# VectorE counts the second half of the last tiles and sums the flag's columns; SP waits for the usual stores behind its branch

**Trace summary.** How to read it: one execution, slowest core, us unless ns; L and a number is a source line. 1 busy time by engine, 2 the same in 40 slices (tenths; PEclk the granted TensorE clock), 3 DMA queues, 4 the chain that set the end, 5 groups by cost and what they waited for, 6 DMA issues and landing times.

```text
span 275.5 us, 2719 instructions
## 1 busy us (share of the span) xinstructions
PE 214.9 (78%) x894; PEld 151.5 (55%) x894; DVE 222.2 (81%) x132; ACT 225.6 (82%) x272; POOL 117.5 (43%) x83
## 2 busy tenths in 40 slices
PE   0529889799988777878886887787688788698995
PEld 0416566576756555556664654554555555466752
DVE  2776876888798898878978978978987987999973
ACT  0648998999987788889868868868877887899984
POOL 0446667685414109257224134134045041083934
PEclk9977999999999999999999999999999999999999
DMA  7999999999999999999999999999999999999996
GB/s 257 436 412 431 419 424 414 427 425 426 421 425 425 421 426 421 422 426 427 421 432 422 426 423 424 423 426 430 418 426 428 421 431 425 407 420 415 410 396 231
DMA packets 15710, 113.92 MB, mean 413 GB/s; under 512 B 2000, under 2 KB 3280, under 8 KB 9168
## 3 DMA queue, kind: packets, MB, share of 16 engines
q1 hardware_dynamic: 11088, 106.96, 92.6%
q10 hardware_dynamic: 4608, 6.79, 6.7%
HBM read 110.85 MB, written 2.88 MB: 413 GB/s over the span
## 4 chain that ended last, share of the span: by engine, by line
DMA 71%; issue 13%; ACT 10%; PE 3%; POOLq 1%; POOL 1%; ACTq 1%; DVE 0%; SPq 0%
DMA x_ring<-in_x_dram 62%; DMA whole<-in_w_dram 8%; ACT is_set L380 7%; PE sums L518 2%; ACT turned L391 1%; ACT whole L372 1%; POOLq L197 1%; POOL is_one L498 1%; ACT results L396 1%; ACT L372 0%; ACTq L366 0%; ACT turned L440 0%; PE sums L573 0%; DVE is_one L614 0%; ACT odd_flag L443 0%
## 5 line engine op out<-in xcount | busy, mean ns | idle before, releaser
L614 DVE TENSOR_SCALAR_CACHE_REDUCE is_one<-x_ring 128x4096 uint8<-128x4096 f32 (+2 forms) x58 | 218.4, 3776 | 45.7 <-DMA x_ring<-in_x_dram 44.5
L380 ACT ACTIVATE is_set<-x_ring 128x2048 fp32r<-128x2048 uint32 (+2 forms) x106 | 190.1, 1796 | 32.1 <-DMA x_ring<-in_x_dram 31.7
L518 PE MATMUL sums<-is_set,low 128*128 128x512 f32 x396 | 133.0, 417 | 57.2 <-ACT is_set L380 42.5
L518 PE MATMUL sums<-is_set,high 128*128 128x512 f32 x396 | 125.2, 397 | 0.0
L518 PEld LDWEIGHTS sums<-is_set,low 128*128 128x128 f32 x396 | 68.3, 191 | 97.4 <-ACT is_set L380 42.7
L474 POOL CAST high<-whole 128x1024 fp32r<-128x1024 f32 (+5 forms) x31 | 27.1, 875 | 141.1 <-ACT whole L372 141.1
L518 PEld LDWEIGHTS sums<-is_set,high 128*128 128x128 f32 x396 | 75.5, 191 | 17.4
L476 POOL TENSOR_TENSOR low<-whole,high 128x1024 fp32r<-128x1024 f32 (+5 forms) x31 | 60.8, 1960 | 2.5
L372 ACT ACTIVATE whole<-whole 128x512 f32<-128x512 f32 (+5 forms) x31 | 16.5, 536 | 7.0 <-DMA whole<-in_w_dram 6.9
L380 ACT ACTIVATION_READ_ACCUMULATOR is_set<-x_ring 128x1 f32 x106 | 19.8, 186 | 0.0
L487 POOL TENSOR_TENSOR total<-total,turned 128x1024 f32<-128x1024 f32 x8 | 19.2, 2399 | 0.0
(11 more groups left out here) (38 smaller groups left out, 14.7 us busy)
## 6 DMA issues: line engine op xcount, KB each, us to landing
x_ring<-in_x_dram SPq DMA_DIRECT2D x42, 2048.0 KB, 21.3
x_ring<-in_x_dram SPq DMA_DIRECT2D x9, 1024.0 KB, 19.1
x_ring<-in_x_dram SPq DMA_DIRECT2D x11, 512.0 KB, 17.8
whole<-in_w_dram ACTq DMA_DIRECT2D x21, 256.0 KB, 9.7
out_dram<-results SPq DMA_DIRECT2D x9, 256.0 KB, 9.1
x_ring<-in_x_dram SPq DMA_DIRECT2D x4, 256.0 KB, 14.3
whole<-in_w_dram ACTq DMA_DIRECT2D x2, 192.0 KB, 7.2
whole<-in_w_dram ACTq DMA_DIRECT2D x4, 64.0 KB, 8.8
```

What stands on the lines that cost most here:

```text
L380: nc.scalar.activation(is_set[chunk.k % SETS][:, 0:length], in_ring(chunk.place, length).bitcast(U32), ACT.Sign, accum_out=set_counts[:, c ...
L518: last = nc.tensor.matmul(sums[:, summing(n, half), :], w, x[:, at:at + HALF], start=first, stop=False, skip_group_check=True)
L614: nc.vector.tensor_scalar(is_one[c % 2][:, 0:length], in_ring(at, length), 1.0, None, ALU.is_equal, ALU.add, accum_out=one_counts[:, c:c + ...
```

**Timings so far.**

| What | Before |
|---|---|
| median time | 277.24 us |
| profiled execution: own time, span | 277.28 us, 275.5 us |
| granted TensorE clock, mean share | 0.988 |
| DMA, mean over the span | 413 GB/s |
| busy: TensorE, VectorE, ScalarE, GpSimd | 214.9, 222.2, 225.6, 117.5 us |
| chain that ended last: x loads | 62% of the span |
| last x load landed (chain of waits) | 267.04 us |
| GpSimd's marks of FINAL (L498) | 2, mean 2775 ns |
| flag loaded by SP, VectorE, TensorE | 467, 540, 485 ns, all from 273.8 us |
| drain at the end: TensorE, SP, VectorE | 274.9, 275.1, 275.2 us |

**Task.**

```python
embs = [jnp.dot(x, w) for x, w in zip(xs, ws)]
emb_sum = embs[0]
q_emb = jnp.dot(xs[0] ** 2, ws[0] ** 2)
for i in range(1, len(xs)):
    emb_sum = emb_sum + embs[i]
    q_emb = q_emb + jnp.dot(xs[i] ** 2, ws[i] ** 2)
fm_ans = 0.5 * (emb_sum ** 2 - q_emb)
return jnp.concatenate([fm_ans] + embs, axis=-1)
```

**Change tried.** VectorE counts the second half of FINAL as it counts all tiles before it, in a column of its own of `one_counts`, and GpSimd marks only the first half. TensorE sums two pieces of marks and not four, and transposes half 0 of the last table's sums between the two halves of `total`. The sum over the flag's columns and the copy to an integer pass from ScalarE to VectorE. SP waits for the usual stores behind its branch on the flag.

```diff
@@ SP
             odd = sp.value_load(odd_flag[0:1, 0:1], min_val=0, max_val=FLAG_MAX)
-            sp.wait_ge(stored, 16 * (NT + 2))
             with sp.If(odd != 0):
...
+            sp.wait_ge(stored, 16 * (NT + 2))
@@ ScalarE
-            act.wait_ge(odd_summed, 1)
-            nc.scalar.activation(flag_terms, sums[0:1, summing(NT - 2, 0), :], ACT.Copy,
-                                 accum_out=flag_sum[:, :]).then_inc(flag_added, 1)
-            act.wait_ge(flag_added, 1)
-            nc.scalar.activation(odd_flag[:, :], flag_sum[:, :], ACT.Copy).then_inc(flag_ready, 1)
@@ GpSimd
-            for half in range(2):
-
-                for load in FINAL.loads[2 * half:2 * half + 2]:
-                    pool.wait_ge(x_landed[load.land], 16 * (load.turn + 1))
-
-                pool.wait_ge(ones_counted, NCOUNTS - 1)
-                nc.gpsimd.tensor_scalar(last_ones[:, half * BATCH:(half + 1) * BATCH],
-                                        in_ring(FINAL.at + half * BATCH, BATCH), 1.0, None, ALU.is_equal
-                                        ).then_inc(masked, 1)
+
+            for load in FINAL.loads[:2]:
+                pool.wait_ge(x_landed[load.land], 16 * (load.turn + 1))
+
+            pool.wait_ge(ones_counted, NCOUNTS - 1)
+            nc.gpsimd.tensor_scalar(last_ones[:, 0:BATCH], in_ring(FINAL.at, BATCH), 1.0, None, ALU.is_equal
+                                    ).then_inc(masked, 1)
@@ TensorE
             n = NT - 1
+            pe.wait_ge(emb_copied, n - 1)
             for half, blocks in enumerate(halves):
                 pe.wait_ge(added, n + half + 1)
...
                 last.then_inc(total_turned, 1)
-            pe.wait_ge(emb_copied, n - 1)
-            for half, blocks in enumerate(halves):
                 pe.wait_ge(sums_copied, n + half + 1)
                 last = turn(n, blocks)
             last.then_inc(sums_turned, 1)
 
             flag = sums[0:1, summing(NT - 2, 0), :]
-            for i in range(4):
-                pe.wait_ge(masked, i // 2 + 1)
+            pe.wait_ge(masked, 1)
+            for i in range(2):
                 nc.tensor.matmul(flag, minus_ones[:, :], last_ones[:, i * HALF:(i + 1) * HALF], start=i == 0,
                                  stop=False, skip_group_check=True)
@@ VectorE
-            def count_ones(at, length, c):
+            def count_ones(at, length, c, to=0):
...
-                    is_one[c % 2][:, 0:length], in_ring(at, length), 1.0, None, ALU.is_equal, ALU.add,
+                    is_one[c % 2][:, to:to + length], in_ring(at, length), 1.0, None, ALU.is_equal, ALU.add,
...
+            for load in FINAL.loads[2:]:
+                dve.wait_ge(x_landed[load.land], 16 * (load.turn + 1))
+
+            count_ones(FINAL.at + BATCH, BATCH, NCOUNTS, 2 * BATCH)
...
-                    dve.wait_ge(ones_counted, NCOUNTS)
+                    dve.wait_ge(ones_counted, NCOUNTS + 1)
...
+            dve.wait_ge(odd_summed, 1)
+            nc.vector.tensor_reduce(flag_sum[:, :], sums[0:1, summing(NT - 2, 0), :], mybir.AxisListType.X, ALU.add
+                                    ).then_inc(flag_added, 1)
+            dve.wait_ge(flag_added, 1)
+            nc.vector.tensor_copy(odd_flag[:, :], flag_sum[:, :]).then_inc(flag_ready, 1)
             dve.wait_ge(flag_ready, 1)
```

More of the change, by code:

```diff
@@ L211, in rec_kernel @@
         is_one = [sb(f"is_one{i}", [P, LOAD * BATCH], U8) for i in range(2)]
-        one_counts = sb("one_counts", [P, NCOUNTS], F32)
+        one_counts = sb("one_counts", [P, NCOUNTS + 1], F32)
         set_counts = sb("set_counts", [P, NCHUNKS + 1], F32)
@@ L301, in rec_kernel @@
         last_ones = is_one[NCOUNTS % 2][:, :].bitcast(BF16)
-        flag_terms = turned[(NT - 1) % 2][0:1, 0:HALF]
         pieces = results[:, 0, :, :].rearrange("p b d -> p (b d)")[:, 0:6 * D].rearrange(
```

**Predicted.** The stream of x bounds the kernel until its last load lands; the change acts on the tail of about 8 us behind it. Terms -0.85 - 0.2 + 0.1 sum to -0.95 us; the forecast was 276.35 us, range 275.9 to 276.95.

**Effect.** About level: a run takes 0.27% less time than it did.

The changed kernel takes 276.46 us (median of 9 executions, 276.29 to 276.78); the kernel before takes 277.24 (9, 277.10 to 277.45). The ratio is 0.9973, 95% interval 0.9963 to 0.9983: 0.78 us faster. The forecast was 276.35 in 275.9 to 276.95.

The account below looks back on a forecast made before the run.

Parts of the forecast that it names:

- The products of the flag come 0.85 us earlier: TensorE at the tail: without GpSimd's second piece, the remaining two products start near 271.3, bringing the flag forward 0.85 us.
- VectorE sums 0.2 us faster than ScalarE: Flag sum at the tail: VectorE's reduction of 512 columns and copy take about 0.7 us against ScalarE's 0.92.
- The extra count makes the additions 0.2 us late, of which 0.1 reaches the transposes: VectorE after the last load: counting 1,024 more columns takes 1.2 us, delaying its first addition; costs 0.1 us.
- The strongest way to a slower kernel: VectorE's count at half rate beside GpSimd's pass, 2.3 us: additions over 1 us late, about 277.9 us; slower overall 0.05.
- The end follows the flag by the time it took before: Closing instructions: no term for changed flag loads; VectorE's drain stood 1.5 us behind the flag; end forecast near 274.6.
- Moving SP's wait is worth little: SP's branch at the end: little gain by itself, as VectorE's branch was as late; keeps the store from cutting the gain.

**Why the prediction was right, and what it had wrong.**

The main cause of the gain is that the flag on which the branches hang no longer waits for GpSimd's second pass over the last tiles, nor for ScalarE, which stood behind it: the flag was ready 1.08 us earlier. The prediction read the first from the profile: GpSimd's two passes took 5.52 us and ended at 272.07, while TensorE was free from 271.3 on. The changed kernel took 276.46 us against 277.24, a ratio of 0.9973 (0.9963 to 0.9983), where 276.35 was forecast: a gain of 0.78 us for one of 0.89. The terms of the forecast add up to 0.95 us, which would be 276.29; the 0.06 us between the two had no term.

Step by step:

- *The products of the flag come 0.85 us earlier.* Right in the mechanism, and a little more came of it. Counted from the start of ScalarE's last sign pass, the last pair started at 5.00 us before and at 4.05 after, 0.95 earlier. With only the count moved to VectorE it was at 4.13, so the count and GpSimd's shorter work bring 0.87, and TensorE's new order 0.08 to 0.12.
- *VectorE sums 0.2 us faster than ScalarE.* This term was mis-sized. The forecast had 0.7 us for VectorE's reduction and its copy, and they took 0.85, where ScalarE took 0.92. With only the sum moved to VectorE, the flag was ready 0.06 us earlier and the time was 277.25 us against 277.31, no difference that can be measured. But for the flag the move was worth more in company: with the count alone moved, the products ended at 271.71 and ScalarE, copying the last embedding and issuing its store, began the sum only at 272.17; with count and sum both moved, it began at once, and the flag was ready at 5.73 us behind the sign pass, not 6.18. What the move brings the flag, 0.45 us, comes from VectorE being free, not from its being faster. In the kernel's time it shows as less, 276.56 us against 277.20 where the count alone had 276.85 against 277.31, since the loads of the flag grew with it (below); that difference is within the intervals. The prediction took 0.85 us for the count by itself; that alone gave the flag 0.44 and the time 0.46 (276.85 us against 277.31).
- *The extra count makes the additions 0.2 us late, of which 0.1 reaches the transposes.* The count was sized rightly, 1.22 us for an estimate of 1.2, also beside GpSimd's pass, which kept its 2.78 us. It made the first addition 0.12 us late, but the second started at 2.11 us behind the sign pass as before at 2.12, and with the count alone the flag's products began 4.13 us behind it where the first pair of before began at 4.15. Nothing reached the transposes. The strongest way to a slower kernel, a count at half rate, therefore didn't come about. Its price of 277.9 us was too high by the forecast's own rows: additions 1.2 us late put the last store at 273.2, its landing at 275.3 and the end at 275.8 us of the span, or some 277.6 for the kernel, an estimate. By the Trainium skill (SBUF — State Buffer, "SBUF: two separate sides") VectorE and GpSimd block one another only when VectorE's operation uses the pair of ports that they share, as in a two-port mode or, against a GpSimd operation that reads SBUF, with two inputs from SBUF. The trace shows no such block: the count took 1.22 us beside GpSimd, just over half of the 2.29 us for 2,048 columns.
- *The end follows the flag by the time it took before.* This was in the sum unsaid, and it failed. From the flag's write to the end of the span it took 1.76 us before and 2.04 after, since the three loads of the flag, 467 to 540 ns before, took 737 to 829. Earlier by a microsecond, they now fall among the last stores, which move until 273.6 us. Without the last two stores the same loads took 468 and 542 ns; with the flag written by VectorE but loaded behind the stores, 467 and 545. So stores in flight made the growth, and it took back 0.28 us of 1.08. Only the sum also came out below its forecast, by 0.13 us; the products were 0.2 us better than the 0.75 net of the delay that was forecast for them. So the range was hit with misses of both signs that nearly cancel, and that part of the closeness is luck; the growth of the loads is why the gain fell short of 0.89.
- *Moving SP's wait is worth little.* Right: with the wait put back ahead of the branch and all else as changed, the kernel took 276.58 us, a ratio of 0.9973 like that of the whole change, and SP's drain came at 274.6 where VectorE's stood at 274.5. The last store landed some 2.2 us behind its issue at 271.84, near 274.04, only 0.3 us later than SP would have begun its branch.

The sum by the traces: 0.95 us from earlier products, 0.07 from the shorter way from products to flag, 0.06 from an earlier landing in the profiled execution, less 0.28 for the loads, makes the 0.8 us by which the span shrank. How the parts divide between the sum on VectorE and the new order is shown by the traces alone; the times of those kernels differ by less than their intervals.

**What to carry to other kernels.**

When a value that ends the program hangs on one engine, look at who is next to hold it: the reader of the result may stand idle today only because the holder is slower, and taking away one holder alone shows the other (here 0.46 us of 0.78). A small piece of work at the tail goes to the engine that is free at that moment, not to the one with the shorter instruction. And an instruction that is brought forward is to be priced among what moves at its new place: a load of a flag beside the last stores isn't the load behind them.

**What the runs showed of the hardware that was not expected.**

A register load of one word from SBUF took longer while stores from SBUF were moving: 463 to 545 ns in every kernel that loaded it behind the stores, in their last 0.3 us or without them; 726 to 829 ns in the three kernels that loaded it 0.7 us or more before their end (the changed kernel, the same with SP's wait put back, and the one with count and sum moved but TensorE's order as before). In these three VectorE's load ended at 273.5 us whether it had started at 272.7 or 272.8, about where the stores ended. That the load waits for the packets ahead of it would explain this, but it doesn't fit SP's load, which took 737 ns in the changed kernel and 726 in the one with TensorE's old order, though it started 0.13 us later there. Why the loads grow stays open, and so does whether DMA traffic other than stores would do the same.

By the Trainium skill (Runtime: NRT & Kernel Launch, "Instruction fetch mechanics") a register load is a round trip over AXI and costs about 200 ns for each register, where a store is not waited for. The traces agree that the load is waited for: in the changed kernel SP's next register operations start at 273.5 us, only behind the end of its load (737 ns from 272.7). The cost was 463 ns or more for the one word here, and the measurement decides. The Trainium skill also states (SBUF — State Buffer, "SBUF: two separate sides") that the engines' ports and the DMA ports of SBUF cannot contend, and that the DMA side's AXI ports are one of two points where contention happens. The loads of the flag grew by 0.27 to 0.29 us beside stores. A register load that goes over AXI as the stores do would fit both statements, but no run here shows by which path it reads SBUF.
